# 16-bit down-weight forms with a casting store, and the gate blocks' token scaling on VectorE

## What was changed

The seven forms of a down job are kept in a float16 buffer of their own and written by one store from float16 in SBUF to fp8 in HBM. The product with the token scales moves from GpSimd to VectorE, right behind the addition that makes the block (in the same in-order list), with a drain between. The default size of the scratch space for software DMA descriptors is replaced by 8192 bytes. The values written are the same.

```diff
--- before.py
+++ after.py
@@ -310,7 +310,7 @@


 def build_nc():
-    nc = bass.Bass("TRN2", target_bir_lowering=False)
+    nc = bass.Bass("TRN2", target_bir_lowering=False, dynamic_dma_scratch_size=8192)

     x_d = nc.dram_tensor("x", [T, D], F32, kind="ExternalInput")
     wq_d = nc.dram_tensor("wqP", [128, DC * D], F32, kind="ExternalInput")
@@ -361,7 +361,7 @@
     ut = tuple(at(178176 + 4096 * k, 1024, F32) for k in range(3))
     stg = tuple(at(190464 + 4096 * k, 1024, F32) for k in range(4))
     wtmp = at(202752, 2048, I16)
-    wdf = (at(63488, 4 * 512, F8), at(206848, 3 * 512, F8))
+    wdf = A("wdf", [128, 7 * 512], F16)


     hform = tuple(at(16384 * k, 32 * 256, F16) for k in range(8))
@@ -472,7 +472,7 @@
     d_g0, s_g0 = S("d_g0"), S("s_g0")
     d_st, s_pc, v_wj, v_wd, d_wdq = [S("d_st%d" % k) for k in range(4)], S("s_pc"), S("v_wj"), S("v_wd"), S("d_wdq")
     v_wf, t_p, s_cp, v_rd = S("v_wf"), S("t_p"), S("s_cp"), S("v_rd")
-    v_gm, p_gm, s_sg, v_h, v_rm = S("v_gm"), S("p_gm"), S("s_sg"), S("v_h"), S("v_rm")
+    v_gm, v_gs, s_sg, v_h, v_rm = S("v_gm"), S("v_gs"), S("s_sg"), S("v_h"), S("v_rm")
     d_h = [S("d_h%d" % k) for k in range(4)]


@@ -533,7 +533,7 @@
         return wslot[q % 2][:, f * 1024:(f + 1) * 1024]

     def df(f):
-        return wdf[f // 4][:, f % 4 * 512:f % 4 * 512 + 512]
+        return wdf[:, f * 512:f * 512 + 512]

     def bank(key, half=0):
         return pair[RING[key] % 3][:, half * 512:half * 512 + 512]
@@ -1163,6 +1163,9 @@
             if st % 2 == 0 and n:
                 v.wait_ge(d_h[k], 16 * n)
             v.tensor_tensor(dst, psum[:], ut[k], ALU.add).then_inc(v_rd)
+            if st % 2 == 0:
+                v.drain()
+                v.tensor_tensor(gt[k], gt[k], sxb[:, b * 1024:(b + 1) * 1024], ALU.mult).then_inc(v_gs)
             if st % 2:
                 hidden(n, k, b, ut[k], order)
                 if k == 1:
@@ -1186,15 +1189,15 @@

             v.wait_ge(s_pc, PIECE["d", j, 1] + 1)
             if j:
-                v.wait_ge(d_wdq, 32 * j)
-            v.tensor_scalar(wdf[0], wtmp, 1.0, -1.0, ALU.min, ALU.max, saturate=False).then_inc(v_wj)
+                v.wait_ge(d_wdq, 16 * j)
+            v.tensor_scalar(wdf[:, 0:2048], wtmp, 1.0, -1.0, ALU.min, ALU.max).then_inc(v_wj)
             v.drain()
-            v.tensor_tensor(df(4), df(1), df(0), ALU.subtract, saturate=False)
-            v.tensor_tensor(df(6), df(3), df(1), ALU.subtract, saturate=False)
+            v.tensor_tensor(df(4), df(1), df(0), ALU.subtract)
+            v.tensor_tensor(df(6), df(3), df(1), ALU.subtract)
             v.drain()
-            v.tensor_tensor(df(5), df(3), df(4), ALU.subtract, saturate=False)
+            v.tensor_tensor(df(5), df(3), df(4), ALU.subtract)
             v.drain()
-            v.tensor_tensor(df(1), df(2), df(5), ALU.subtract, saturate=False).then_inc(v_wd)
+            v.tensor_tensor(df(1), df(2), df(5), ALU.subtract).then_inc(v_wd)

         for st in range(NS):
             A, B, C = pair[st % 2], pair[2], pair[3]
@@ -1466,7 +1469,7 @@
             s.activation(ut[k], psum[:], AF.Copy).then_inc(s_cp)

         def silu(n, k, order):
-            s.wait_ge(v_gm, n + 1) if k == 3 else s.wait_ge(p_gm, 3 * n + order)
+            s.wait_ge(v_gm, n + 1) if k == 3 else s.wait_ge(v_gs, 3 * n + order)
             s.activation(gt[k], gt[k], AF.Silu, scale=wscl[:, 0:1]).then_inc(s_sg)

         for st in range(NS):
@@ -1692,12 +1695,12 @@
             off = ((r % 2) * 7 + DFORM[HSWEEPS[k]]) * 16384 + half * 8192
             y.dma_start(wdb[n % 3], wdq_d.ap()[:, off:off + 8192]).then_inc(d_wb[n % 3], 16)

-        y.wait_ge(d_wdq, 32 * (NS - 1))
+        y.wait_ge(d_wdq, 16 * (NS - 1))
         y.wait_ge(t_p, 7 * (NS - 1) + 4)
         weight_load(0)
         weight_load(1)
         weight_load(2)
-        y.wait_ge(d_wdq, 32 * NS)
+        y.wait_ge(d_wdq, 16 * NS)
         y.wait_ge(v_fT, 1)
         y.dma_start(f_d.ap().rearrange("o (p t) -> (o p) t", t=128), rowt[:]).then_inc(d_fT, 16)

@@ -1799,13 +1802,7 @@
             c, dp = j // 2, j % 2
             g.wait_ge(v_wd, j + 1)
             to = wdq_d.ap().rearrange("p (q f c o) -> p q f c o", q=2, f=7, c=32)[:, dp, :, c, :]
-            g.dma_start(to[:, 0:4], wdf[0].rearrange("p (f o) -> p f o", f=4)).then_inc(d_wdq, 16)
-            g.dma_start(to[:, 4:7], wdf[1].rearrange("p (f o) -> p f o", f=3)).then_inc(d_wdq, 16)
-
-        def gate_scale(st, k, b, order):
-
-            g.wait_ge(v_rd, 3 * st + order)
-            g.tensor_tensor(gt[k], gt[k], sxb[:, b * 1024:(b + 1) * 1024], ALU.mult).then_inc(p_gm)
+            g.dma_start(to, wdf[:].rearrange("p (f o) -> p f o", f=7)).then_inc(d_wdq, 16)

         def h_load(n):
             m = h_ring(n)
@@ -1820,13 +1817,11 @@
             g.dma_start(at(65536 + 16384 * k, 4096, F32), h_d.ap()[:, (5 + 4 * k) * 1024:(9 + 4 * k) * 1024]
                         ).then_inc(d_hx[k], 16)

-        g.wait_ge(d_sxb, 16)
         for st in range(NS):
             n = st // 2
             if st % 2 == 0:
                 if n:
                     h_store(n - 1, 3, 4)
-                gate_scale(st, 0, 0, 1)
             else:
                 h_store(n, 0, 1)
             if st == NS - 1:
@@ -1834,10 +1829,7 @@
                 hx_load(1)
             for j in down_jobs(st - 1)[1:]:
                 forms_store(j)
-            if st % 2 == 0:
-                gate_scale(st, 2, 1, 2)
-                gate_scale(st, 1, 1, 3)
-            else:
+            if st % 2:
                 h_store(n, 2, 2)
                 if st == NS - 1:
                     g.wait_ge(t_p, 7 * (NS - 1) + 5)
```

## The program it belongs to

```python
def _quant_weight(w):
    scale = jnp.mean(jnp.abs(w)) + EPS
    return jnp.clip(jnp.round(w / scale), -1.0, 1.0), scale
def _quant_act(x):
    s = jnp.max(jnp.abs(x), axis=-1, keepdims=True) / 127.0 + EPS
    return jnp.clip(jnp.round(x / s), -128.0, 127.0), s
def _qlinear(x, w):          # einsum on the quantised values, times both scales
    ...
xn = _layernorm(x)
gate = silu(_qlinear(xn, w_gate)); up = _qlinear(xn, w_up)      # 2048 -> 8192
x = x + attention(xn, wq, wk, wv, wo) + _qlinear(gate * up, w_down)   # causal, 32 heads, 8 kv heads
```

## The kernel as it stood

| what | before |
|---|---|
| median of 3 runs | 4283.55 us |
| profiled execution: its own time; span of its slowest core | 4279.64 us; 4278.1 us |
| busy share of the span: TensorE, VectorE, ScalarE, GpSimd | 90%, 63%, 47%, 22% |
| L797, the gate and up matmuls, x7168 | 1583.3 us busy, idle before them 77.9 us, 62.0 of it ended by VectorE's L1165 |
| L1165, VectorE's additions of the corners, 128x1024 float32, x192 | 234.5 us, 1221 ns each |
| L1808, GpSimd's products with the token scales, 128x1024 float32, x96 | 242.7 us, 2528 ns each |
| L888, the down matmuls, x3584 | 791.2 us busy, idle before them 40.1 us |
| stores of the forms: 256 KB and 192 KB, x64 each | landing after 5.0 and 6.1 us (median) |

### Profiler output for the unedited kernel

The page is one execution under the profiler, slowest core; times in us unless marked ns, Lnnn a source line. Parts: engine busy times, 40 slices in busy tenths (PEclk is TensorE's granted clock), DMA queues, the critical chain, the costliest instruction groups (busy, mean ns, idle before and its releaser), DMA issues.

```text
span 4278.1 us, 62325 instructions; the slowest of 8 cores (4245.8 to 4278.1 us)
## 1 busy us (share of the span) xinstructions
PE 3869.4 (90%) x21080; PEld 1630.3 (38%) x21080; DVE 2697.3 (63%) x2967; ACT 2005.5 (47%) x2394; POOL 925.9 (22%) x880
## 2 busy tenths in 40 slices
PE   4999788888888899999999899999999879999998
PEld 2444322222222244444444344444444324444443
DVE  5746578888888812565666787788888763333330
ACT  3533367777777720266665554455555321111210
POOL 3775311000000000022212232222322311111200
PEclk8999899999999999999999999999999989999999
DMA  7367535454454347677776666666666688898975
GB/s 173 112 130 229 182 86 149 148 153 146 146 151 139 101 154 257 194 247 240 236 230 209 217 211 202 203 206 215 207 207 211 188 273 246 245 269 219 279 191 145
DMA packets 254852, 828.71 MB, mean 194 GB/s; under 512 B 58672, under 2 KB 75216, under 8 KB 233424
## 3 DMA queue, kind: packets, MB, share of 16 engines
q1 hardware_dynamic: 195216, 623.37, 47.1%
q0 software_dynamic: 59328, 201.36, 17.0%
HBM read 690.39 MB, written 155.21 MB: 198 GB/s over the span
## 4 chain that ended last, share of the span: by engine, by line
PE 53%; DVE 15%; DMA 15%; issue 7%; DVEq 5%; ACT 3%; POOL 1%; ACTq 0%; SPq 0%; POOLq 0%
PE pair L797 22%; PE pair L888 10%; DMA arena<-h_s 8%; PE pair L629 6%; DVE mx L982 4%; PE pair L777 4%; DMA wdq_s<-arena 3%; DVE mx L987 2%; PE pair L699 2%; PE pair L684 2%; DMA arena<-wgP 2%; PE pair L652 1%; PE pair L641 1%; PE pair L703 1%; DVE arena L1192 1%
## 5 line engine op out<-in xcount | busy, mean ns | idle before, releaser
L797 PE MATMUL pair<-arena 128*128 128x512 f16 x7168 | 1583.3, 384 | 77.9 <-DVE arena L1165 62.0
L797 PEld LDWEIGHTS pair<-arena 128*128 128x128 f16 x7168 | 706.5, 99 | 954.2 <-issue 135.0
L888 PE MATMUL pair<-arena 128*128 128x512 fp8e4 x3584 | 791.2, 383 | 40.1 <-ACT arena L1510 38.2
L1424 ACT ACTIVATE arena<-arena,zerov,wsinv 128x1024 int16<-128x1024 f32 x384 | 462.3, 1234 | 658.5 <-DMA arena<-wuP 205.7
L1359 ACT ACTIVATE arena<-pair 128x1024 bf16<-128x1024 f32 x544 | 550.7, 1021 | 195.3 <-PE pair L688 192.6
L888 PEld LDWEIGHTS pair<-arena 128*128 128x128 f16 x3584 | 351.5, 99 | 480.5 <-issue 71.3
L982 DVE TENSOR_REDUCE mx<-pair 128x2 f32<-128x1024 f32 x384 | 463.7, 1222 | 109.2 <-PE pair L652 105.0
L1165 DVE TENSOR_TENSOR arena<-pair,arena 128x1024 f32<-128x1024 f32 x192 | 234.5, 1221 | 314.8 <-PE pair L797 312.7
L1808 POOL TENSOR_TENSOR arena<-arena 128x1024 f32<-128x1024 f32 x96 | 242.7, 2528 | 627.8 <-DVE arena L1165 627.8
L629 PE MATMUL pair<-arena 128*128 128x512 bf16 x1536 | 353.5, 384 | 7.1 <-DMA arena<-wkP 6.3
L1466 ACT ACTIVATE arena<-pair 128x1024 f32<-128x1024 f32 x192 | 195.7, 1020 | 288.0 <-PE pair L797 249.0
(11 more groups left out here) (142 smaller groups left out, 4049.0 us busy)
## 6 DMA issues: line engine op xcount, KB each, us to landing
arena<-wgP SPq DMA_DIRECT2D x256, 512.0 KB, 5.0
arena<-wuP SPq DMA_DIRECT2D x256, 512.0 KB, 5.5
arena<-wdT SPq DMA_DIRECT2D x256, 512.0 KB, 6.1
arena<-wdq_s SPq DMA_DIRECT2D x112, 1024.0 KB, 8.2
h_s<-arena POOLq DMA_DIRECT2D x128, 512.0 KB, 6.9
arena<-h_s POOLq DMA_DIRECT2D x112, 512.0 KB, 14.7
arena<-x SPq DMA_DIRECT2D x32, 1024.0 KB, 6.9
y<-arena SPq DMA_DIRECT2D x16, 1024.0 KB, 9.2
```

Of the source, the lines that this page charges most:

```text
L797: ins = t.matmul(dst[:, e * 512:(e + 1) * 512], w[:, c * 128:(c + 1) * 128], x[:, c * 1024 + e * 512:c * 1024 + (e + 1) * 512], start=firs ...
L888: ins = t.matmul(dst[:, e * 512:(e + 1) * 512], h[:, cc * 256 + e * 128:cc * 256 + (e + 1) * 128], wdb[m % 3][:, c * 512:(c + 1) * 512], s ...
L1424: return s.activation(out, src, AF.Identity, bias=zerov[:], scale=scale)
```

## Timing with the edit

New time over old: 1.0118, so slower.

The changed kernel takes 4379.36 us (median of 4 runs, 4341.58 to 4624.08), the kernel before 4298.22 us in the same comparison. The ratio is 1.0118, with a 95% interval of 1.0068 to 1.0169: about 1.2% slower. The median of the changed kernel holds two executions in which one die ran at a lower granted clock; the ratio leaves such executions out, so it, and not the two medians, is what to read.

The account below looks back on a forecast made before the run. It took matmuls waiting for VectorE's late additions beside the down jobs to bound the gate and up stages. 4283.6 - 55 (waits) - 35 (clock) + 5 (casting store, scratch) is about 4198 us, range 4155 to 4245.

Parts of the forecast that it names:

- VectorE's additions hold TensorE up beside the down jobs, 58 us per 1000: Gate and up stages beside the down jobs: matmuls wait 64 us per 1000, 58 of them for VectorE's additions.
- This gives back 55 us of waiting, and the clock 35 more: Gate and up stages: about 55 of 64 us of waiting return, perhaps 35 more from the clock over some 1100 us.
- VectorE is late because an odd stage has two down jobs, while an even stage has slack: Gate and up stages: an odd stage has two down jobs beside its products and maxima; two shorter jobs save about 5 us.
- A job's operations fall from 5.0 to 2.4 us: Down job on VectorE: in 16 bits the clamp takes 0.69 us and a subtraction about 0.43, together 2.4 instead of 5.0.
- The long clamp and the long first subtraction were delay by GpSimd's products: Down job on VectorE: clamp at 1.75 us and first subtraction at 1.23 beside 0.69 look delayed by GpSimd's departing products.
- The moved products fit into the even stages: Even stages: three products of 1.22 us added, 2.6 saved; VectorE's load falls from 85 to some 76%.
- The clock comes back with the pauses gone: Gate and up stages: clock, 0.97 beside down jobs, returns to 1.00 without TensorE pauses, perhaps 35 us.
- One larger casting store may land later and hold up the next clamp: 5 us, together with the smaller scratch: Down jobs: late store delays the next clamp, which waited 26 us; smaller scratch may delay GpSimd's down-projection loads; both 5 us.
- The strongest way to the other side: Down jobs: late casting stores cost VectorE 2 us in each of 64 jobs, weight loads late too; about 4300 us.

## Review

### Why the prediction was wrong

The prediction said 4198 us, about 2% faster; the change made the kernel 1.2% slower. Main cause: the forms of a down job, cast from 16 bits to fp8 by the store itself, land so late that VectorE waits for them with the clamp of the next job, and the additions TensorE needs stand behind that clamp in VectorE's list. VectorE waited 175.9 us for these landings in the slowest core, where it had waited 33.9, and the matmuls 94.6 us for its additions instead of 62.0. With the store made plain and all else left as changed, the ratio went from 1.012 to 0.980; with the cast kept and only the wait taken away it was 0.973.

Point by point:

- *VectorE's additions hold TensorE up beside the down jobs, 58 us per 1000.* Right. Wherever VectorE was on time (the last three rows), that wait vanished and the gate and up stages shortened. From their first to their last matmul, in the profiled core:

| kernel | first to last | length, us | ratio of the whole |
|---|---|---|---|
| before | 1754.0 to 3414.8 | 1660.8 | 1 |
| changed | 1745.9 to 3456.0 | 1710.1 | 1.0118 |
| product moved alone | 1750.0 to 3388.1 | 1638.1 | 0.992 |
| changed, plain store | 1755.5 to 3330.1 | 1574.6 | 0.9798 |
| changed, cast without the wait | 1749.5 to 3323.0 | 1573.5 | 0.9734 |
| changed, cast store issued ahead of a hidden block's store | 1756.4 to 3329.3 | 1572.9 | 0.9792 |

- *This gives back 55 us of waiting, and the clock 35 more.* Right in sum, wherever the wait for the store was small: the gate and up stages came out 86 to 88 us shorter than before.
- *VectorE is late because an odd stage has two down jobs, while an even stage has slack.* The load was read rightly, the place was not. The second job of an odd stage stands in VectorE's list behind the first addition of the next even stage, and 19 of 20 waits of the matmuls for an addition (2400 to 3400 us, before) stood at that even stage's second addition. The forecast for the additions held all the same, since the shorter jobs relieve that stretch too; but one of the three moved products stands in it, so it has less room than was thought.
- *A job's operations fall from 5.0 to 2.4 us.* Right: the clamp went from 1748 to 696 ns and a subtraction from 693 to about 425.
- *The long clamp and the long first subtraction were delay by GpSimd's products.* Right: with the product moved alone the same fp8 clamp took 1224 ns instead of 1748, the same subtraction 693 instead of 1227. The Trainium skill, page "SBUF — State Buffer", section "Who interferes with whom", says that VectorE and GpSimd share one pair of SBUF ports, and that whichever instruction takes it first blocks the other. By that page the delay goes when GpSimd stops computing, and the trace agrees.
- *The moved products fit into the even stages.* Right in effect: with the product alone moved the ratio was 0.992. VectorE's load from 2400 to 3300 us was 81% before (the forecast began at 85, from one stretch of 100 us). It fell to 69% in the changed kernel, below the forecast 76, because the pairs of stages had become longer; with the plain store it was 79%.
- *The clock comes back with the pauses gone.* Right where they went: over 2400 to 3300 us the granted clock was 1.00 with the plain store and with the two other runs in which the wait was small, 0.97 before, and 0.96 in the changed kernel, where the pauses grew.
- *One larger casting store may land later and hold up the next clamp: 5 us, together with the smaller scratch.* This is the step that failed. It was priced as a small addition to the 26 us of waiting there had been. In truth the time from the issue of an odd stage's first store to the second job's clamp is fixed by what VectorE does between, 9.4 to 9.8 us in the changed kernel, and that is just long enough for a plain store: with the plain store, which landed there after 7.6 to 10.8 us (median 9.7, 2400 to 3300 us), the clamp waited 1.2 us at most. The casting store landed after 12.3 to 20.8 us at the same place (median 15.2, core 4), and every microsecond above 9.7 became a wait: 7.29 us in one pair, 11.45 in the pair before. In all the wait comes to 8.6 us per pair of stages (175.9 us over some 20.5 pairs), in front of an addition that frees TensorE; the forecast gain of about 5 us from two shorter jobs was eaten and more. The term was put at 5 us in all. The waiting grew by 142 us (175.9 less 33.9), and in time the term measured about 136 us: the gate and up stages took 1710.1 us with the cast and 1574.6 with the plain store. With 136 in place of the 5 the sum is 4283.6 - 55 - 35 + 136 = 4330 (an estimate from these rows), and the measured ratio of 1.0118 on 4283.6 is 4334. The smaller scratch had no part in it that shows: with it and the plain store, what follows the last gate and up matmul took 855.4 us, 863.3 before.
- *The strongest way to the other side: the casting stores land late, VectorE waits for the single buffer, and the weight loads come late too; about 4300.* The first two parts were the mechanism, and its price of 2 us a job was close (142 us over 64 jobs is 2.2); its time of about 4300 us was nearer than the forecast, and still short of the 4334 that the ratio gives. The third was not: with the cast in place and the wait taken away ScalarE waited 262.6 us for w_up, with a plain store 265.2.

Why the cast store is late: its packet records in the trace are 57344 of 512 bytes at some 62 ns each, where the plain stores before had 7168 of 4096 bytes (the difference on the software queue) at 212 ns, the mean of all packets of that size on the queue. That is 57344 x 62 ns / 16 = 222 us of all sixteen engines, beside 7168 x 212 / 16 = 95. Per job it is 3.5 us of all engines instead of 1.5. So the packets' own time explains part of the 16.9 us. Another part is the company: right behind the hidden block's store the plain one, too, took 9.7 us (median), against 5.3 over all its places. Issued ahead of that store and not behind it, the casting store landed after 10.5 to 13.6 us, and the loss turned into a ratio of 0.979. That the packets, and not the two bytes read for each byte written, make the cast slow was not tried by itself. The Trainium skill, page "DMA: Bandwidth & Descriptors", section "Two DMAs through the same engine are not ordered", says that descriptors within one queue of one DMA engine start in order; by that, a store behind another on GpSimd's queue lets the other's packets go first. The two runs, behind and ahead, agree with it. The move also gave the store 3.2 us more until the clamp (12.9 us instead of 9.7), beside some 4 us of earlier landing; both were needed, as 11 us are still above 9.7.

What stays open: the cores of one execution differ far more than before. In the profiled run core 7 waited 119.6 us for the landings and its matmuls 36.4 us for the additions, and it ended at 4199.3 us; core 4 waited 175.9 and 94.6 and ended at 4344.0. Behind the hidden block's store the casting store of core 7 landed after a median of 12.4 us, that of core 4 after 15.2. The landing, the wait and the span go together, but what makes one core's stores later than another's was not tried. And of the 65.9 us by which the slowest span grew, 49.3 lie in the gate and up stages and about 25 in what follows (888.0 us after the last gate and up matmul instead of 863.3), less 8 ahead of them. In the down stages the matmuls of core 4 waited 64.4 us instead of 40.1 at a clock of 0.96; core 7 needed 841.5 us there. No run was made for that part.

### What to carry to other kernels

When a store's type, size or packet form changes, do not price it by the wait that it had: measure the slack from its issue to the next write of its buffer, at the tightest place of the cycle, and compare it with the landing (9.7 us of slack against 9.7 for the plain store and 15.2 for the casting one). A wait for a buffer in an in-order list costs what stands behind it, so put the short, needed operations ahead of it, or issue the store as soon as its data is ready: moving one store ahead of another in GpSimd's list turned a loss of 1.2% into a gain of 2.1% (interval 0.4 to 3.8%). The cast in the store cost no instruction here, but eight times the packets for the same bytes; look at the number of packets beside the bytes.

### What the hardware showed that was not expected

- The same 448 KB per job, to the same rows of HBM, went as packets of 4096 bytes in a plain store and as packets of 512 bytes in a casting one: 58304 packets on the software queue against 108480.
- The 50,176 more packets alone were harmless: at a DMA share of 0.88 with the casting stores against 0.73 with the plain one (2400 to 3300 us), the gate and up stages took 1573.5 and 1574.6 us.
- A float16 subtraction of 128x512 takes 425 ns on VectorE and an fp8 one 693; a clamp of 128x2048 from int16 takes 696 ns into float16 and 1224 into fp8.
